# The embedding sum in four parts, one weight chunk and one product term earlier, and eight more dummy products, in a one-layer language-model tower

## The edit

- The positions' DMA and the three small ones are asked for after chunk 2 of the q and k weights instead of ahead of it.
- VectorE forms x in four parts of 128 positions, each after its own gather, and TensorE transposes each part after its own piece of the sum. The maximum waits for all four.
- GpSimd waits for all four parts before it starts on the low part of chunk 2.
- TensorE does the first term of chunk 2 before the transposes of x instead of after them.
- Eight more dummy products run once the q half of chunk 0 has landed.
- VectorE does the last two low parts of the v and o product (vo_lo_part) before, not after, the split of the second normalised tile (zt_parts(1)).

```diff
--- before.py
+++ after.py
@@ -44,6 +44,7 @@
 LATE = (0, 1, 2, 3)
 LAST = LATE[-1]
 WARM_UPS = 34
+BRIDGE = 8
 QK_ORDER = (2, 3, 0, 1)
 HALF = 2 * P
 
@@ -268,11 +269,11 @@
             sp.dma_start(raw_qk[:, 0, 0, :], wqk[0:P, 0, :]).then_inc(q0_loaded, 16)
             sp.dma_start(idx[:, :], x_idx).then_inc(idx_loaded, 16)
             pair(raw_qk, wqk, 1, qk_loaded)
+            pair(raw_qk, wqk, 2, qk_loaded)
             sp.dma_start(pos_sb[:, :, :], pos.rearrange("(j p) e -> p j e", p=P)).then_inc(pos_loaded, 16)
             sp.dma_start(conv_f[:, :, :], conv_w).then_inc(conv_loaded, 16)
             sp.dma_start(conv_bias[:, :], conv_b.rearrange("(p a) -> p a", a=1)).then_inc(conv_loaded, 16)
             sp.dma_start(spos_f[:, :, :], spos).then_inc(conv_loaded, 16)
-            pair(raw_qk, wqk, 2, qk_loaded)
             sp.wait_ge(gathered[NT - 1], 16)
             pair(raw_qk, wqk, 3, qk_loaded)
             for c in range(NT):
@@ -409,6 +410,7 @@
 
             constants()
             gather()
+            pool.wait_ge(xs_ready, NT)
             wqk2_lo_part(1)
             wqk2_lo_part(0)
             tok_h()
@@ -644,7 +646,9 @@
             def warm_up():
 
                 pe.wait_ge(warm_ready, 1)
-                for _ in range(WARM_UPS):
+                for n in range(WARM_UPS + BRIDGE):
+                    if n == WARM_UPS:
+                        pe.wait_ge(q0_loaded, 16)
                     pe.matmul(tr[1][:, 0:P], q_t[:, 0, 0:P], q_t[:, 0, 0:P], start=True, stop=True)
 
             def keep_warm(count):
@@ -653,8 +657,8 @@
                     pe.matmul(s_bank[LATE[0]][:, :], q_t[:, 0, cols(LATE[0])], w_t[:, 0, :], start=True, stop=True)
 
             def tok_x():
-                pe.wait_ge(xs_ready, 1)
                 for j in range(NT):
+                    pe.wait_ge(xs_ready, j + 1)
                     ins = pe.transpose(tok[0][:, cols(j)], xs[:, j, :], ident[:, :])
                 ins.then_inc(x_ps, 1)
 
@@ -855,9 +859,10 @@
             warm_up()
             qk_terms(0, (0, 1, 2))
             qk_terms(1, (0, 1, 2))
+            qk_terms(2, (0,))
             pe.wait_ge(consts, 9)
             tok_x()
-            qk_terms(2, (0, 1))
+            qk_terms(2, (1,))
             tok_conv()
             tok_sel(0)
             qk_terms(2, (2,))
@@ -952,9 +957,9 @@
                 dve.wait_ge(pos_loaded, 16)
                 for j in range(NT):
                     dve.wait_ge(gathered[j], 16)
-                dve.scalar_tensor_tensor(out=flat(xs), in0=flat(xs), scalar=EMB_SCALE, in1=flat(pos_sb),
-                                         op0=ALU.mult, op1=ALU.add).then_inc(xs_ready, 1)
-                dve.wait_ge(xs_ready, 1)
+                    dve.scalar_tensor_tensor(out=xs[:, j, :], in0=xs[:, j, :], scalar=EMB_SCALE, in1=pos_sb[:, j, :],
+                                             op0=ALU.mult, op1=ALU.add).then_inc(xs_ready, 1)
+                dve.wait_ge(xs_ready, NT)
                 dve.tensor_reduce(nmx[:, 0, :], xs[:, :, :], AX_X, ALU.max, negate=True).then_inc(tok_max, 1)
 
             def tok_conv_max():
@@ -1200,9 +1205,9 @@
             vo_lo_part(0)
             vo_lo_part(1)
             normalise(3)
-            zt_parts(1)
             vo_lo_part(2)
             vo_lo_part(3)
+            zt_parts(1)
             zt_parts(2)
             ffn_weight_max()
             v_lo_part(0)
```

## What the kernel has to compute

```python
# sequences (8, 512); every core takes one row
x = emb_table[sequences] * sqrt(128) + positional_encoding(512, 128)
x = transpose(x, (0, 2, 1))                      # 128 x 512 for one sequence
xc = conv(x_pad, conv_w, taps=3) + conv_b        # along the positions
y0 = concat([x,  einsum('bjt,jk->bkt', softmax(x,  axis=1), spos0)])
y1 = concat([xc, einsum('bjt,jk->bkt', softmax(xc, axis=1), spos1)])
h = concat([y0, y1])                             # 512 x 512
h = h + attention(layernorm(h), qkv, o_proj, gamma, beta)   # causal, with its own norm and residual
h = h + quantised_ffn(layernorm(h), ffn_weight, ffn_bias)
```

## Where the time went without the edit

| what | value |
|---|---|
| time, three runs | 94.12 us median, 93.67 to 99.56 |
| profiled execution | 93.36 us, span of the slowest core 91.6 us |
| spans of the cores | 89.0 (core 1) to 91.6 us (core 0) |
| mean granted TensorE clock | 0.978 on core 0, 1.000 on cores 1 and 5 |
| busy share of the span, core 0 | TensorE 88%, VectorE 68%, GpSimd 54%, ScalarE 47% |
| chain that ended last, by engine | TensorE 52%, GpSimd 19%, DMA 8%, issue 7%, VectorE 6%, ScalarE 3% |
| issue to landing, median | raw_qk chunk 6.4 us, positions 7.7 us, convolution weights 6.5 us, gather 3.1 us |

### Its profile

How to read it: one execution, slowest core, us unless ns; L and a number is a source line. 1 busy time by engine, 2 the same in 40 slices (tenths; PEclk the granted TensorE clock), 3 DMA queues, 4 the chain that set the end, 5 groups by cost and what they waited for, 6 DMA issues and landing times.

```text
span 91.6 us, 1314 instructions; the slowest of 8 cores (89.0 to 91.6 us)
## 1 busy us (share of the span) xinstructions
PE 80.8 (88%) x452; PEld 66.6 (73%) x452; DVE 62.0 (68%) x116; ACT 43.1 (47%) x93; POOL 49.8 (54%) x75
## 2 busy tenths in 40 slices
PE   5949970899999999999999999999999999998710
PEld 5927850778888778886889989979999877764400
DVE  0142836468259959889999549978468638689860
ACT  4024040392987962888235222124239558568200
POOL 5008778050499988876940080009991800758860
PEclk9999999579999999999999999999999999999998
DMA  0998820699988600000000000000000000030035
GB/s 12 247 200 257 274 68 4 211 226 319 317 208 193 254 0 0 4 0 7 0 7 0 0 0 0 0 0 0 7 0 0 0 0 0 0 115 0 0 136 208
DMA packets 4214, 7.49 MB, mean 82 GB/s; under 512 B 944, under 2 KB 1968, under 8 KB 4208
## 3 DMA queue, kind: packets, MB, share of 16 engines
q1 hardware_dynamic: 3648, 6.63, 25.0%
q10 hardware_dynamic: 432, 0.52, 1.7%
q0 software_dynamic: 128, 0.26, 1.3%
HBM read 6.36 MB, written 1.05 MB: 81 GB/s over the span
## 4 chain that ended last, share of the span: by engine, by line
PE 52%; POOL 19%; DMA 8%; issue 7%; DVE 6%; ACT 3%; DVEq 0%; SPq 0%; POOLq 0%; ACTq 0%
PE acc L641 12%; PE acc L754 11%; POOL wvo_lo L335 9%; PE tr L780 5%; DMA idx<-in_x_idx 5%; DMA xs<-in_emb,idx 3%; PE acc L851 3%; PE acc L702 3%; PE tok L780 3%; POOL xs L315 3%; PE acc L807 3%; PE acc L799 3%; PE acc L800 3%; PE tok L641 2%; POOL ln L351 2%
## 5 line engine op out<-in xcount | busy, mean ns | idle before, releaser
L335 POOL TENSOR_TENSOR wvo_lo<-raw_vo,wvo_hi 128x512 fp32r<-128x512 f32 x6 | 8.9, 1522 | 4.0 <-ACT wvo_hi L448 4.0
L448 ACT ACTIVATE wqk_hi<-acc 128x512 fp32r<-128x512 f32 x8 | 4.8, 598 | 13.2 <-PE acc L754 6.9
L641 PE MATMUL acc<-zt_hi,qk_hi 128*128 128x256 f32 x32 | 9.1, 285 | 0.0
L641 PE MATMUL acc<-zt_lo,qk_hi 128*128 128x256 f32 x32 | 9.0, 280 | 0.0
L641 PE MATMUL acc<-zt_hi,qk_lo 128*128 128x256 f32 x32 | 9.0, 280 | 0.0
L918 DVE TENSOR_TENSOR wqk_lo<-acc,wqk_hi 128x512 fp32r<-128x512 f32 x8 | 5.4, 680 | 4.3 <-ACT wqk_hi L448 4.2
L315 POOL DMA_INDIRECT xs<-in_emb,idx x4 | 5.1, 1270 | 5.4 <-DMA idx<-in_x_idx 4.5
L503 ACT ACTIVATE zt<-tok,bet,gam 128x128 f32<-128x128 f32 x16 | 6.1, 470 | 3.3 <-PE tok L743 3.3
L448 ACT ACTIVATE wqk_hi<-raw_qk 128x1024 fp32r<-128x1024 f32 (+1 forms) x4 | 3.8, 954 | 7.9 <-DMA raw_qk<-in_wqk 7.9
L754 PE MATMUL acc<-vo_hi,zt_hi 128*128 128x512 f32 x16 | 6.5, 409 | 0.2 <-DVE vo_lo L918 0.2
L375 POOL TENSOR_SCALAR raw_qk<-raw_qk 128x512 f32<-128x512 f32 x4 | 2.6, 645 | 7.3 <-DVE raw_qk L1166 7.3
(11 more groups left out here) (190 smaller groups left out, 250.4 us busy)
## 6 DMA issues: line engine op xcount, KB each, us to landing
raw_vo<-in_wvo SPq DMA_DIRECT2D x4, 512.0 KB, 8.6
raw_qk<-in_wqk SPq DMA_DIRECT2D x3, 512.0 KB, 6.4
raw_qk<-in_ffn_w SPq DMA_DIRECT2D x1, 1024.0 KB, 9.9
out<-raw_vo SPq DMA_DIRECT2D x3, 256.0 KB, 2.0
raw_qk<-in_wqk SPq DMA_DIRECT2D x1, 256.0 KB, 4.7
raw_qk<-in_wqk ACTq DMA_DIRECT2D x1, 256.0 KB, 4.9
pos_sb<-in_pos SPq DMA_DIRECT2D x1, 256.0 KB, 7.7
fb_bc<-in_ffn_b SPq DMA_DIRECT2D x1, 256.0 KB, 10.1
```

The lines of the kernel that those rows point to most:

```text
L335: pool.tensor_tensor(wvo_lo[:, c, a, :], raw_vo[:, c, a, :], wvo_hi[:, c, a, :].bitcast(F32), ALU.subtract).then_inc(wvo_lo_ready, 1)
L448: return act.activation(dst, src, ACT.Copy, **kw)
L641: ins = pe.matmul(out_ap, l, r, start=(n == 0), stop=(n == len(terms) - 1))
```

## On the chip

The kernel now needs 7.8% more time.

The changed kernel took 100.82 us in the median of four runs (100.45 to 101.1), the kernel before 96.84 us in the median of its four (93.67, 94.12, 99.56, 99.88). The ratio is 1.0777, with a 95% interval of 1.0654 to 1.09: slower.

A forecast was written before the change was run, and what follows sets the result against it. The prediction took the kernel to be bound by x where the change acts; 2.5 us up to the convolution and about 0.3 us from the exchange made 2.8 us, some of it lost to late weights: 91.4 us, 90.2 to 93.2.

The forecast's parts named there:

- the 0.50 behind TensorE's idle 3.07 us: After TensorE's wait for x, the clock is 0.50; a shorter idle time may bring back about 1 us, counted half.
- a slower kernel: For the whole kernel, a time slower by over 2% was given a chance of 0.03.
- The forecast gain of 2.8 us: Whole kernel: 2.5 us up to the convolution and about 0.3 us from the exchange on VectorE.
- The step up to the convolution: From x to the convolution: 1.4 + 0.6 + 1.0 - 1.0, with half of the clock's 1.0, 2.5 us earlier.
- The last part of x: Behind the last gather only a quarter of the sum stands, about 0.4 us; x whole about 1.4 us earlier.
- the second term: In chunk 2, after the transposes, it waits about 1 us for GpSimd, which starts about 1.7 us later.
- What comes earlier here should stay earlier: From x to the end TensorE has hardly a gap, so time saved up to the convolution should last.
- this loss: Weight chunks, still asked for only after the last gather, now come late and lose some of the 2.8 us; unsized.
- The exchange on VectorE: Ahead of 42.73 us, it removes most of TensorE's wait, about 0.3 us.
- the dummy products bring nothing: Ahead of x, the dummy products fill time and bring nothing by themselves.
- The strongest way to the other side: TensorE still drops to the low clock through the convolution, late low parts push h back; nothing gained, about 94.5 us.

## Looking back

### Why the prediction was wrong

**The main cause of the measured time is TensorE's clock at 0.81 of full speed from about 20 us to the end, on both cores of one or two pairs of neighbours.** The prediction gave 91.4 us; the kernel took 100.82. In the four runs of the changed kernel, cores with the low clock took 95.9 to 99.3 us (97.5 in the mean) and the others 88.5 to 92.1 (90.2), and the slowest core sets the time. On the profiled slowest core, products of 512 columns followed each other every 0.23 us up to 19 us and every 0.26 us from 21 us on. The kernel before takes the same on either kind of core: 97.7 and 90.3 us, in the mean of seven later runs. So the change hardly moved the time of a core; what rose was the odds that some core is a slow one. Every run of the changed kernel had the fall, the kernel before had it in 16 of 41 runs on three chips. Without it the changed kernel would take about what the kernel before takes without it, not what was forecast: in its four runs the slowest core at the high clock took 90.9 to 92.1 us, in three later runs of the kernel before that had no fall the slowest took 91.5 to 92.3.

**The step that failed first: the prediction counted with one low state of the clock only,** the 0.50 behind TensorE's idle 3.07 us, and put any other at nothing without a reason. What it said of the 0.50 was right for the profiled run: the idle time went, and with it the low stretch. That something else makes a run long stood in the numbers before: runs of the same kernel at 93.67 and at 99.56 us, 6% apart. The prediction does not speak of it and gave a slower kernel 0.03. The Trainium skill, on its page "TensorE: Matmul & The Clock Gate" (Part 1), describes a peak-current limit that puts a whole die at 13/16 of 2.4 GHz, 1.95 GHz, when several of its cores are under load. The level agrees (0.81 in the rows); the extent does not, as here it took single pairs, down to cores 2 and 3 alone in one run of the changed kernel, while the other six kept 0.98 to 1.00.

**Which part brings it is in part open.** That an edit can move the odds is shown on one chip: with x held back until 17 to 18 us and TensorE kept busy meanwhile, none of 13 runs had the fall, against 8 of 17 of the kernel before. That the whole change raises them is likely: 4 of 4 runs against 2 of 4 beside it (by their times), and without the dummy products 5 of 5 against 4 of 7; that both should come out so by chance has odds of about 1 in 30 (an estimate from these counts). So the eight dummy products are not needed for it. Nor is it x coming early by itself: with the eight dummies taken away and the first term of chunk 2 put back behind x, it was in 3 of 12 runs, against 8 of 17 of the kernel before beside it. It was in every run of the two kernels that had both the early x and that term ahead of it (9 of 9), and in 7 of 35 runs of four kernels with the early x, in which the term was put back, replaced by unread products or left out. Only one of these four, with the term put back, shared a chip with one of the two (2 of 4 runs against 5 of 5, which chance alone gives once in six), so the odds are compared mostly across chips, and those of the kernel before differed by chip (5 of 28, 9 of 68 and 4 of 68 pairs). That the moved term is the part that matters is therefore a guess.

**What the mechanism is, is open.** The first theory, that full-speed work of TensorE up to 20 us brings the fall and a stretch at half clock prevents it, fell: with x held back until 17 to 18 us there was no fall in 17 runs, and it made no difference whether TensorE idled meanwhile, multiplied constants, or multiplied weights at full clock. What these three kernels have in common is that everything behind x comes later: with the weights multiplied, the convolution ended at 22.1 us in the mean of eight cores, against 19.1. Filling the gap ahead of x while the term stayed in its old place gave none in 6 runs, so the closed gap alone was not seen to do it. An earlier convolution alone was not seen to do it either: with the dummies taken away and the term put back it ended as early as in the changed kernel (19.2 against 19.1 us in the mean of eight cores), and the odds were not raised. Leaving the term out gave 2 in 13, but there half clock came back on six of eight cores and the convolution was late again, at 20.5 us. The load of a core by itself does not decide: core 4 of the changed kernel had TensorE busy without a gap from 18 to 24 us, as core 6 had, and more work on the other engines up to 22 us, and kept its clock. Whether it is the load of several cores at the same moment, no run here tells.

**The forecast gain of 2.8 us, step by step.** It would not have come without the fall either, and here lies the second step that failed.

- The step up to the convolution was right on the slowest core: forecast 2.5 us earlier, measured 3.0 (19.26 against 22.30 us). The last part of x took 0.29 us behind the last gather, and the second term waited 1.03 us for GpSimd, as forecast. In the mean of the eight cores it was 1.8 us, as cores without the half-clock stretch had less to gain.
- "What comes earlier here should stay earlier" failed. Behind the convolution ScalarE splits the weight chunks, which are asked for only after the last gather. Before, it waited 1.80 us for the convolution; with the dummies taken away and the term put back it waited 3.94 us for the last q and k chunk on the slowest core, and the first high part of the v and o weights began at 22.75 us instead of 22.99. So 2.9 us of earlier convolution became 0.24, and that kernel took 1.0016 of the time before (interval 0.9979 to 1.0054). The prediction named this loss and gave it no number. Of the 1.8 us that the changed kernel's convolution is earlier in the mean of its cores, 1.2 are left at the start of GpSimd's chain of low parts (21.6 against 22.8 us). Rows before would have warned: on core 6, which had no half clock around 16 us and whose convolution ended at 19.90 us, ScalarE waited 0.80 us for the last q and k chunk already, and 0.30 us for the first of v and o, which it could split only at 21.00 us.
- The exchange on VectorE was forecast as a gain of 0.3 us, more than the 0.22 us of idle time in its row, and cost about 0.4. From the start of GpSimd's chain to the end of the core, seven of eight cores took 67.4 to 67.6 us before, and the four cores of the changed kernel at high clock took 67.8 to 68.0; with the dummy products alone, without the exchange, it was 67.3 to 67.5 on all eight. TensorE's wait of 0.22 us for the low part of v and o turned into one of 0.74 us for the low part of the second tile. The split of that tile now stands behind two operations of together 1.29 us, and so falls into the time of GpSimd's scaling of h: its two operations took 0.87 and 1.14 us there, against 0.42 and 0.69 before. That GpSimd's work is what slows them is compatible with the rows and was not tested by itself.
- That the dummy products bring nothing was right: with them alone the kernel before took 93.69 us in its fastest run, against 93.32.

The strongest way to the other side that the prediction named, a low clock through the convolution, was not the one that came.

### What to carry to other kernels

When a kernel on all cores has runs some 6% apart, look at every core's granted clock before predicting anything: an edit that changes how often the lower level comes outweighs microseconds saved on the path. When a wait is removed, ask what the next engine in line will wait for instead, and read it from a core on which the wait was already short; here such a core was in the trace before. Where a saving is lost, measure from one fixed event to the end of each core in both kernels: the same difference on every core, as the 0.4 us of the exchange here, points to one stage. Count a state of the clock per core and over many runs of several variants on one chip, as one profile of each shows nothing of its odds.

### What was not expected of the hardware

- Beside 1.00 and 0.50, TensorE's granted clock has a level of 0.81 here that starts at 19.8 to 21.2 us in the two profiled runs that show it, and holds to the end. It takes both cores of a neighbouring pair, and one, two or three pairs in a run. It costs a core some 7 us of 90 (97.5 against 90.2 us in the mean).
- The cores of a pair do not get their weights at the same time: in the changed kernel without the dummies and with the term put back, cores 0 and 1 asked for the same chunk at 14.42 and 13.59 us, could split it from 21.22 and from 16.91 us on, and took 91.7 and 88.6 us.
- A kernel with a wait added was faster than one without it: 95.79 us with TensorE held back until 17 to 18 us, 99.7 us for the changed kernel without the dummies, on the same chip. The first had the fall in none of its 4 runs, the second in all 5.
- Two operations of VectorE on the same shape took 0.87 and 1.14 us while GpSimd scaled h, and 0.42 and 0.69 us in the kernel before, ahead of it.
